# Linear attention and mixture of experts on one core: scores split around the products with the states, 64-row products within a chunk, all transposed outputs through SBUF

**Profiler page.** The page is one execution under the profiler, slowest core; times in us unless marked ns, Lnnn a source line. Parts: engine busy times, 40 slices in busy tenths (PEclk is TensorE's granted clock), DMA queues, the critical chain, the costliest instruction groups (busy, mean ns, idle before and its releaser), DMA issues.

```text
span 667.9 us, 23411 instructions
## 1 busy us (share of the span) xinstructions
PE 647.3 (97%) x9380; PEld 552.2 (83%) x9380; DVE 529.4 (79%) x1568; ACT 446.4 (67%) x888; POOL 250.3 (37%) x285
## 2 busy tenths in 40 slices
PE   7999999999999999999999999999989999999995
PEld 6788878888888888788888888887779999999983
DVE  6877888887898788888878987888888788566684
ACT  5766685679557766866785577577646666666656
POOL 6400014135114312340352143123305767766675
PEclk9999999999999999999999999999999999999999
DMA  7440010011101000100111010001041234354446
GB/s 221 147 89 2 3 34 18 18 35 34 33 12 58 18 19 19 50 18 18 34 35 34 12 38 6 18 20 34 2 114 35 74 102 130 105 152 137 148 147 193
DMA packets 46956, 40.30 MB, mean 60 GB/s; under 512 B 9153, under 2 KB 41537, under 8 KB 46849
## 3 DMA queue, kind: packets, MB, share of 16 engines
q1 hardware_dynamic: 37264, 25.78, 14.1%
q0 software_dynamic: 4784, 10.39, 4.6%
q10 hardware_dynamic: 4800, 2.62, 1.4%
HBM read 23.12 MB, written 15.66 MB: 58 GB/s over the span
## 4 chain that ended last, share of the span: by engine, by line
PE 70%; DVE 15%; ACT 9%; issue 2%; DMA 1%; POOL 1%; DVEq 0%; SPq 0%; ACTq 0%; POOLq 0%
PE banks_o L786 9%; PE banks_sc L603 5%; PE banks_o L580 5%; PE bank_u L616 4%; PE banks_o L595 3%; PE bank_q L460 3%; PE bank_q L464 3%; PE bank_q L461 3%; DVE work L1345 3%; PE bank_u L573 3%; PE bank_k L460 2%; PE banks_sc L474 2%; ACT work L974 2%; PE banks_sc L460 2%; PE bank_k L464 2%
## 5 line engine op out<-in xcount | busy, mean ns | idle before, releaser
L1804 POOL DMA_INDIRECT routed_rows<-routed,slot x64 | 63.1, 985 | 139.6 <-DVE slot L1341 104.7
L897 ACT ACTIVATE work<-bank_u 128x384 f32<-128x384 f32 x64 | 31.4, 491 | 71.9 <-PE bank_u L616 71.6
L1361 DVE TENSOR_TENSOR work<-banks_sc,causal 128x1024 f32<-128x1024 f32 x64 | 77.7, 1215 | 0.0
L786 PE MATMUL banks_o<-w,work 128*128 x624 | 76.2, 276 | 0.1
L786 PEld LDWEIGHTS banks_o<-w,work 128*128 128x128 f32 x624 | 73.0, 192 | 0.5 <-issue 0.3
L580 PE MATMUL banks_o<-v_aug,work 128*64 128x65 f32 x2048 | 70.7, 222 | 0.0
L580 PEld LDWEIGHTS banks_o<-v_aug,work 128*64 128x64 f32 x2048 | 65.3, 138 | 0.0
L1345 DVE SCALAR_TENSOR_TENSOR work<-bank_k,work 128x512 f32<-128x512 f32 x64 | 44.1, 689 | 21.0 <-ACT work L974 21.0
L1345 DVE SCALAR_TENSOR_TENSOR work<-bank_q,work 128x512 f32<-128x512 f32 x64 | 43.9, 686 | 18.8 <-ACT work L968 18.4
L603 PE MATMUL banks_sc<-work 64*64 64x128 f32 (+1 forms) x2048 | 55.4, 246 | 3.3 <-DVE oT_lo L1216 2.5
L1794 POOL TENSOR_TENSOR gT_lo<-work,gT_hi 128x512 fp32r<-128x512 f32 x28 | 37.2, 1348 | 50.4 <-DVE gT_hi L1275 50.4
(11 more groups left out here) (336 smaller groups left out, 1825.9 us busy)
## 6 DMA issues: line engine op xcount, KB each, us to landing
work<-in_L_attn_x SPq DMA_DIRECT2D x16, 256.0 KB, 3.1
xg_more<-routed_rows SPq DMA_DIRECT2D x20, 132.0 KB, 2.3
work<-routed_rows SPq DMA_DIRECT2D x19, 132.0 KB, 2.3
stage<-in_L_ffn_w SPq DMA_DIRECT2D x8, 256.0 KB, 2.7
moe_input<-routed SPq DMA_DIRECT2D x8, 256.0 KB, 2.2
work<-moe_input ACTq DMA_DIRECT2D x8, 256.0 KB
v_aug<-expert_results SPq DMA_DIRECT2D x4, 512.0 KB, 6.3
out<-work SPq DMA_DIRECT2D x6, 256.0 KB, 4.3
```

Source lines behind the costliest of these rows:

```text
L786: mm = pe.matmul(Y[t % 2][:, blk(k)], hTe[t % 2][:, f, blk(k)], w2[:, bass.ds(e[t] * F + f * D, D)], start=(f == 0), stop=(f == NF - 1))
L1361: dve.tensor_tensor(am_all.rearrange("p (x m) s -> p x (m s)", m=2), sc_banks.rearrange("p (x s) -> p x s", s=2 * P), causal[:, :, :].rear ...
L1804: pool.indirect_dma_start(rows_d, bass.IndirectOffsetOnAxis(slot[:, k, c:c + 1], 0), routed[:, c, k, :], None).then_inc(sct, 16)
```

**Old kernel.**

- median of three runs: 670.93 us (670.41 to 671.26)
- the profiled execution's own time: 669.67 us
- its span in the profile: 667.9 us
- TensorE matmuls busy: 647.3 us, 97%
- TensorE weight loads busy: 552.2 us, 83%
- VectorE busy: 529.4 us, 79%
- ScalarE busy: 446.4 us, 67%
- GpSimd busy: 250.3 us, 37%
- chain of waits that ended last: PE 70%, DVE 15%, ACT 9%, issue 2%
- granted clock of TensorE: 0.998

**Reference program.**

```python
Q = _phi((x @ Wq).reshape(b, t, H, DH))          # H = 16 heads of DH = 64, phi = elu + 1
K = _phi((x @ Wk).reshape(b, t, H, DH))
V = (x @ Wv).reshape(b, t, H, DV)
KV = jnp.einsum('bhti,bhtj->bhtij', K, V)
S = jnp.cumsum(KV, axis=2)                        # causal: token t sees tokens up to t
z = jnp.cumsum(K, axis=2)
num = jnp.einsum('bhti,bhtij->bhtj', Q, S)
den = jnp.maximum(jnp.einsum('bhti,bhti->bht', Q, z), EPS_DEN)[..., None]
out = (num / den).transpose(0, 2, 1, 3).reshape(b, t, H * DV)
return out @ Wo
```

**Patch.** The products within a chunk are put in another order, and four of sixteen contract only 64 rows; the output rows of chunks 2 and 3 are then stored with their halves swapped, and `otr` puts them back. `scores` takes the chunks it is to do, and the first two chunks' scores stand in front of `across` in all steps but p = 2 (after the first sequence) and p = 3 (before the last one). The output of every pair but the last is copied from `bkF` to `o_raw` in SBUF before its high and low parts are made, and the scores wait for that copy instead of the low part. The projected output is copied in order, by one instruction.

```diff
         def saved(g):
-            return (g + 1) % PAIRS in (7, 0, 1, 4) and g + 1 < B * PAIRS
+            return g + 1 < B * PAIRS
...
             def otr(g):
                 pe.wait_ge(o_sb, g + 1)
-                turn(bkF, lambda c: on[:, c, :]).then_inc(ot_mm, 1)
+                for c in range(CH):
+                    at = bkF[:, blk(c)].rearrange("p (m j) -> p m j", m=2)
+                    mm = pe.transpose(at if c < CH // 2 else at[:, ::-1, :], on[:, c, :], ident[:, :])
+                mm.then_inc(ot_mm, 1)
...
+            def landing(c, n):
+                return HEADS[c // 2 if n == c % 2 else 1 - c // 2]
...  (columns)
+                for cs in ((0, 2), (1, 3)):
+                    for h in range(2):
+                        for c in cs:
+                            pe.matmul((bkG, bkH)[h][landing(c, 1 - c % 2), blk(c, DV1)], am[h][:, c, HEADS[1 - c % 2]],
+                                      va[:, c, 2 * p + h, :], start=(cs == (0, 2)), stop=False)
+                for c in (0, 2, 1, 3):
+                    h = 1 - c % 2
+                    pe.matmul((bkG, bkH)[h][landing(c, c % 2), blk(c, DV1)], am[h][:, c, HEADS[c % 2]],
+                              va[:, c, 2 * p + h, :], start=False, stop=False)
                 for c in range(CH):
-                    for h in range(2):
-                        for rows in HEADS:
-                            pe.matmul((bkG, bkH)[h][rows, blk(c, DV1)], am[h][:, c, rows],
-                                      va[:, c, 2 * p + h, :], start=(c == 0), stop=False)
+                    h = c % 2
+                    pe.matmul((bkG, bkH)[h][landing(c, c % 2), blk(c, DV1)], am[h][HEADS[h], c, HEADS[h]],
+                              va[HEADS[h], c, 2 * p + h, :], start=False, stop=False)
...  (across)
-                    if c == 2 and g + 1 < B * PAIRS:
-                        pe.wait_ge(v_sb, min(CH + g + 1, 2 * CH * B))
-                    for n, rows in enumerate(HEADS):
+                    for n in range(2):
                         for h, hs in enumerate(HEADS):
-                            mm = pe.matmul((bkG, bkH)[h][rows, blk(c, DV1)], qT[cur][hs, blk(2 * c + n, DH)],
+                            mm = pe.matmul((bkG, bkH)[h][landing(c, n), blk(c, DV1)], qT[cur][hs, blk(2 * c + n, DH)],
                                            state[hs, c - 1, :], start=False, stop=(c == CH - 1))
...
-            def scores(g):
+            def scores(g, pairs):
...
-                for c in range(0, CH, 2):
+                for c in pairs:
...
-                mm.then_inc(sc_mm, 1)
+                if pairs[-1] == CH - 2:
+                    mm.then_inc(sc_mm, 1)
...  (step of TensorE)
+                behind_t = (p == 2 and not first) or (p == 3 and not last)
+                if g > 0 and behind_t:
                     across(g - 1)
-                if g == 0:
-                    pe.wait_ge(k_phi, 1)
-                if g > 1 and saved(g - 2):
+                pe.wait_ge(k_phi, g + 1)
+                if g > 0:
+                    pe.wait_ge(v_sb, min(CH + g, 2 * CH * B))
+                if g > 1:
                     pe.wait_ge(ot_raw, saves(g - 2))
-                elif g > 1:
-                    pe.wait_ge(ot_lo, g - 1)
                 if p == 4 and not first:
                     pe.wait_ge(gelu_sb, b * NF)
-                scores(g)
+                if g > 0 and not behind_t:
+                    scores(g, (0,))
+                    across(g - 1)
+                    scores(g, (2,))
+                else:
+                    scores(g, (0, 2))
...  (p == 3, before the fourth product of the feed-forward network)
-                        pe.wait_ge(ot_lo, g)
+                        pe.wait_ge(ot_raw, saves(g - 1))
                         ffn1(b - 1, 3, bkF)
...  (ScalarE)
             def y_copy(b):
                 act.wait_ge(wo_mm, PAIRS * (b + 1))
-                to, at = (a.rearrange("p (c m j) -> p c m j", m=2, j=P) for a in (colT, bkY[:, :]))
-                copy(to[:, :, 0, :], at[:, :, 0, :])
-                to, at = (a[:, :, 1, :].rearrange("p c (m j) -> p c m j", m=2) for a in (to, at))
-                copy(to, at[:, :, ::-1, :]).then_inc(yT_sb, 1)
+                copy(colT, bkY[:, :]).then_inc(yT_sb, 1)
```

**After the run.** New time over old: 1.0144, so slower.

The changed kernel takes 680.18 us (679.98 to 680.43), against 670.75 us for the one before in the same runs: ratio 1.0144, 95% interval 1.0131 to 1.0156. It is slower by 9.4 us. The forecast was 667.5 us, with 661.5 to 672.5 as its range.

A forecast was written before the change was run, and what follows sets the result against it. In the attention part TensorE's stream or waits were taken to bound the kernel, unless another engine's chain ends later. The terms -4 - 3.5 - 1 + 6 gave -2.5 us, put at 667.5 us, range 661.5 to 672.5.

The forecast's parts named there:

- The step in front of the gelus: Fifth pair's scores wait for gelus: copy moves their end 0.6 us, products with states lose 0.35; 6 us over seven batches.
- Elsewhere ScalarE has the room for the copies: Outside the fourth pair's step, where ScalarE works without a gap into the gelus, the extra 590 ns copies fit on ScalarE.
- The scores no longer wait for the low half, 3.5 us: On TensorE, scores stop waiting for the older output's low half: 3.1 us between 20 and 440, some 3.5 in all.
- The first scores give VectorE time to finish the states, 1 us: The first scores give VectorE time to finish the states, a gain of about 1 us.
- 4 of 7 us remain of the smaller products: 64-row products save 0.11 us a step, 7 us over 64; about half lies where mask or gelus end last, 4 remain.
- The way to the slower side: Late gelus and states push mask and feed-forward chain, 1.6 us a batch, gains hidden in VectorE's waits: 674 us; slower 0.17.

**Why the prediction missed.**

**The main cause.** The kernel works in 64 steps, one for each of eight pairs of heads (counted 0 to 7, so pair 4 is the fifth) in each of eight sequences; from the second sequence on, the feed-forward and routing work of the sequence before is mixed in. The change costs 9.4 us because it puts 0.6 us of ScalarE work ahead of results that other engines wait for, and puts the products with the states behind waits that they do not have. With the extra copies to SBUF alone the kernel took 677.59 us against 670.38, 7.2 us slower; with the smaller products and the copies but the old order 675.98 us; with all three 680.18 us. So about 7 us come from the copies, 4 us from the order on top of them, and the new products give back 1.6 to 2.0 us (the larger figure is theirs alone, 668.35 us). The shares hold in this sequence of changes only: the order alone, without the copies, took 683.95 us, 13.6 us slower.

**The step in front of the gelus: right.** On ScalarE the output's copies stand ahead of the table load and the four gelus of the feed-forward network, whose banks the scores of pair 4 write. The forecast said that the copy moves the gelus by 0.6 us, and that the products with the states, 0.35 us, then stand behind the same wait: 0.9 us in each of seven sequences. The step of pair 4 got 1.0 us longer (9.13 to 10.13; 0.9 in the last sequence), 6.9 us in all against 6 in the sum. Taking only the copy of pair 2 away gave back 0.66 us of it, and putting only the products with the states in front again gave back 0.34 us. The first of these also showed what was not forecast: in the first sequence the same copy delays the transposed keys, 0.66 us once.

The Trainium skill, page "ScalarE: Activation LUTs", section "What ACT_TABLE_LOAD costs", gives about 1283 ns for a table load, and 186 ns plus 0.833 ns an element for an activation with immediate operands. The trace agrees: each load took 1.28 us. By the second figure a copy of 512 columns would be an estimated 613 ns; the trace has 590 ns out of PSUM and 631 ns out of SBUF. The same section adds about 1380 ns of drain to every switch to another set. The changed kernel's trace does not have it: ScalarE's copy ahead of the load ends at 285.27, the load starts at 285.29 and the first gelu at 286.58, 1.31 us in all.

**"Elsewhere ScalarE has the room for the copies": this step failed first.** ScalarE was busy 67% of the time and did have idle time, but after the copy, not before the use of its result. The low half on VectorE is made of the high half, and VectorE works in a fixed order: it waited 7.8 us for high halves instead of 2.6, and the normalised rows and the top-2 selection behind them came later. Pair 6's step lost 0.25 us, pair 7's 0.16, pair 3's 0.05: with the copies alone just as in the changed kernel. That is 0.46 us in a sequence, and 2.6 us in all, which the sum did not have; in the last sequence nothing of it shows.

**"The scores no longer wait for the low half, 3.5 us": the wait went, the gain did not come.** TensorE's 3.1 us of waits for it are gone. But in pair 6's step of the sequences with mixed-in work the next result that TensorE needs, the normalised rows, came later than before: TensorE stood 0.83 us there. In the kernel before these rows were ready only 0.13 us before TensorE came to them, so the wait for the low half had hidden a second one that ends almost as late. Only in the first sequence, where no such wait follows, did the gain show: 0.54 and 0.56 us in the steps of pairs 6 and 7, 1.1 us instead of 3.5.

**"The first scores give VectorE time to finish the states, 1 us": wrong in sign.** From the second sequence on TensorE did not wait for the states in the steps of pairs 4 and 5. There the products with the states now end later, and VectorE's division waits for them, 1.40 us in pair 4's step and 0.34 in pair 5's (13.0 us in all instead of 1.9). In pair 5's step this goes on to the mask, the second residual and the projection of keys. With the old order that step took 6.91 us, with the new one 7.25. That is 2.4 us over seven sequences, and a loss instead of the gain. Where TensorE did wait for the states, 0.57 us in the step of pair 2 of the first sequence, the new order won 0.25 us, once.

**"4 of 7 us remain of the smaller products": mis-sized.** The saving is 0.11 us a step, as estimated from the rows before, but the products alone made the kernel 2.0 us faster. Of the eight steps in a sequence only those of pairs 1 and 5 got shorter by it. In the others the saving did not reach the next step: in pair 0's, TensorE waits 0.51 us for the mask instead of 0.40. In pair 5's, the new order cost more than it gave (7.25 us, against 7.03 before the change). The Trainium skill, page "TensorE: Matmul & The Clock Gate", section "Part 3: Packing small matmuls — row/col tiling", says that small products placed in different row and column groups run at the same time. The trace agrees: the eight instructions of the 64-row form, spread over both halves of the rows and of the columns, took 0.11 us from their start to the next stage's, 14 ns each, where sixteen of the form with 128 rows took 0.46 us, 29 ns each.

**The way to the slower side** was named: late gelus and late states that push the mask and the feed-forward chain too, at 1.6 us a sequence. From the third sequence to the seventh 1.55 us came, but part of this agreement is luck, as 0.46 us of it came by the copies ahead of the low half. It said that the gains would be hidden, and yet its 674 us come out only if all 8.5 us of them are still taken off (670.9 + 7 x 1.6 - 8.5 = 673.6). Without them it would have been 682 us; 680.18 were measured.

**The sum with measured terms**, the first from its own run and the others from the lengths of the steps: the smaller products -2.0, the wait for the low half -1.1, the states -0.3 and +2.4, pair 4's step +6.9, the late low half +2.6, and the transposed keys of the first sequence +0.7 make +9.2 us. The medians differ by 9.4 us.

**What to carry to other kernels.**

An engine with idle time has no room where the idle time lies behind the work in question: look for who waits next for the result of each instruction that is pushed back, on every engine down the chain. A wait that a change takes away counts only if the next wait on the same engine ends earlier too, so read the next two, not one. Before work is moved behind other work, list the waits of the work in front: what fills a wait today is lost when it is put behind it.

**What the runs showed of the hardware that was not expected.**

Changing from weight loads of 128 rows to weight loads of 64 rows takes time of its own. Within the 128-row form the loads start 29 ns apart on average and overlap, as each takes 138 ns: sixteen took 0.46 us to the next group's start. Within the 64-row form they start 14 ns apart: eight took 0.11 us. But the eight loads of 128 rows just ahead of the 64-row ones took 0.39 us to the next group's start, against 8 x 29 ns = 0.23 us. The difference of 0.16 us is not spread over them. It is one pause at the change: the first 64-row load starts 207 ns after the last one of 128 rows, 69 ns after the end that the profile gives for that one, and within 3 ns of this in all 64 steps of the kernel with the smaller products alone. In the changed kernel it is the idle time of 3.4 us ahead of the 49 groups of 64-row loads, 0.07 us each.

The kernel before has this pause too, ahead of the products with the states: its 32 instructions took 1.08 us, against 32 x 29 ns = 0.93 us. So the change moved the pause and did not add one, and the saving is that of the form alone, 8 x (29 - 14) ns = 0.12 us. No run tried what the pause comes from.
